# Layer 2 attention of a two-layer conditioned transformer: another order of row maxima, weighings and row sums, and an interleaved projection tail

## The edit

The row maxima run up to two pairs ahead, with the three first tiles of pair p + 2 and the last of pair p + 1 taken in pair p, spread between other work. The values are weighed in two runs of two key tiles for each pair in place of four runs of one. The turned maxima go to bank 6 in place of bank 4. The sums over the keys are taken for two pairs (four heads) at once, in four groups of 32 output partitions in place of two of 64, and `part_sum` has two buffers. In the projection stage the value tiles stand between the query and key tiles, GpSimd normalises the last sequence's outputs from tile 6 on in place of tile 8, and the four tiles of the output projection, the transposes, the gate and the first maxima are interleaved. On VectorE the first maxima (`start1_dve`) move behind the projection, and the normalisation and gate of the last sequence are spread over pairs 1 to 4. ScalarE copies the turned maxima after the second of the four exponentials in place of the fourth. Not shown in the diff are the last sequence's end, which moves to other banks, the four small stores of the sums in place of two, and renamed arguments.

```diff
@@ -530,8 +531,6 @@
 
         def max_scores_pe(b, p, q):
             n = b * PAIRS + p
-            if q == 0 and n > 0:
-                nc.tensor.wait_ge(a1["shift_row"], n)
             if n * QT + q > 0:
                 nc.tensor.wait_ge(a1["max"], n * QT + q)
             for odd in range(2):
@@ -541,10 +540,15 @@
             mm.then_inc(a1["max_scores"], 1)
 
         def turn_shift_pe(b, p):
-            nc.tensor.wait_ge(a1["shift_col"], b * PAIRS + p + 1)
+            n = b * PAIRS + p
+            nc.tensor.wait_ge(a1["shift_col"], n + 1)
+            if p == 1:
+                nc.tensor.wait_ge(a1["shift_row"], n)
+            elif p > 1:
+                nc.tensor.wait_ge(a1["raw"], n - 1)
             for q in range(QT):
                 for odd in range(2):
-                    mm = nc.tensor.matmul(PS[odd_rows(odd), 4, q * P:(q + 1) * P], shift_col[:, odd, q, :],
+                    mm = nc.tensor.matmul(PS[odd_rows(odd), 6, q * P:(q + 1) * P], shift_col[:, odd, q, :],
                                           ident16[:, :], start=True, stop=True)
             mm.then_inc(a1["shift_turned"], 1)
 
@@ -571,7 +575,9 @@
         def weigh_pe(b, p, kt):
             n = b * PAIRS + p
             nc.tensor.wait_ge(a1["exp"], n * QT + kt + 1)
...
-            if kt == 0 and n > 0:
+            if kt == 0 and p + 1 < PAIRS:
+                nc.tensor.wait_ge(a1["shift_row"], n + 2)
+            elif kt == 0:
                 nc.tensor.wait_ge(a1["raw"], n)
             for odd in range(2):
                 h = 2 * p + odd
@@ -580,56 +586,48 @@
             if kt == QT - 1:
                 mm.then_inc(a1["pv"], 1)
 
-        def sums_pe(b, p):
-            nc.tensor.wait_ge(a1["part_sum"], b * PAIRS + p + 1)
-            where = one_first[:, :] if p == 0 else one_at[:, PAIRS - p:PAIRS - p + HD1]
-            for odd in range(2):
-                mm = nc.tensor.matmul(PS[odd_rows(odd), 7, :], where, part_sum[:, odd, :],
-                                      start=(p == 0), stop=(p == PAIRS - 1))
+        def sum_row(p, odd):
+            return (2 * (p % 2) + odd) * QW
+
+        def sums_pe(b, quad):
+            nc.tensor.wait_ge(a1["part_sum"], b * PAIRS + 2 * quad + 2)
+            where = one_first[:, :] if quad == 0 else one_at[:, QUADS - quad:QUADS - quad + QW]
+            for two in range(2):
+                for odd in range(2):
+                    row = sum_row(two, odd)
+                    mm = nc.tensor.matmul(PS[row:row + QW, 7, :], where, part_sum[two][:, odd, :],
+                                          start=(quad == 0), stop=(quad == QUADS - 1))
             mm.then_inc(a1["sums"], 1)
 
         def attn1_pe(b):
-            nc.tensor.wait_ge(p1["lo"], (b + 1) * NS)
-            if b > 0:
-                tokens_pe(b - 1)
-            max_scores_pe(b, 0, 0)
-            max_scores_pe(b, 0, 1)
-            if b > 0:
-                gate_pe(b - 1)
-            max_scores_pe(b, 0, 2)
-            max_scores_pe(b, 0, 3)
-            turn_shift_pe(b, 0)
-            nc.tensor.wait_ge(a1["v_sbuf"], (b + 1) * 2 * QT)
             for p in range(PAIRS):
-                after, before = p + 1 < PAIRS, p > 0
                 scores_pe(b, p, 0)
-                if before:
-                    weigh_pe(b, p - 1, 2)
                 shift_scores_pe(b, p, 0)
-                if after:
-                    max_scores_pe(b, p + 1, 0)
                 if b > 0 and p == 0:
                     nc.tensor.wait_ge(g["logits"], b)
                 scores_pe(b, p, 1)
                 shift_scores_pe(b, p, 1)
-                if before:
+                if p + 1 < PAIRS:
+                    max_scores_pe(b, p + 1, 3)
+                if p > 0:
+                    weigh_pe(b, p - 1, 2)
                     weigh_pe(b, p - 1, 3)
-                if after:
-                    max_scores_pe(b, p + 1, 1)
+                if p + 2 < PAIRS:
+                    max_scores_pe(b, p + 2, 0)
                 scores_pe(b, p, 2)
                 shift_scores_pe(b, p, 2)
-                if after:
-                    max_scores_pe(b, p + 1, 2)
-                weigh_pe(b, p, 0)
-                if after:
-                    max_scores_pe(b, p + 1, 3)
+                if p + 1 < PAIRS:
+                    turn_shift_pe(b, p + 1)
                 scores_pe(b, p, 3)
                 shift_scores_pe(b, p, 3)
+                if p + 2 < PAIRS:
+                    max_scores_pe(b, p + 2, 1)
+                weigh_pe(b, p, 0)
                 weigh_pe(b, p, 1)
-                if before:
-                    sums_pe(b, p - 1)
-                if after:
-                    turn_shift_pe(b, p + 1)
+                if p > 0 and p % 2 == 0:
+                    sums_pe(b, p // 2 - 1)
+                if p + 2 < PAIRS:
+                    max_scores_pe(b, p + 2, 2)
             weigh_pe(b, PAIRS - 1, 2)
...
@@ -659,57 +657,55 @@
                 exponentials(p, 1)
                 if p > 0:
                     copy_out(p - 1)
-                if b > 0 and p == 1:
+                if b > 0 and p == 3:
                     gate_act(b - 1)
+                if p + 1 < PAIRS:
+                    copy_shift(p + 1)
                 exponentials(p, 2)
                 exponentials(p, 3)
-                if p + 1 < PAIRS:
-                    copy_shift(p + 1)
             copy_out(PAIRS - 1)
 
+        def maximum_dve(b, p, q):
+            n = b * PAIRS + p
+            nc.vector.wait_ge(a1["max_scores"], n * QT + q + 1)
+            nc.vector.tensor_reduce(negm[:, n % 2, :, q], PS[:, 4:6, :], AX.X, ALU.max, negate=True)\
+                .then_inc(a1["max"], 1)
+
+        def column_dve(b, p):
+            n = b * PAIRS + p
+            if n > 0:
+                nc.vector.wait_ge(a1["shift_turned"], n)
+            nc.vector.wait_ge(a1["max"], (n + 1) * QT)
+            nc.vector.tensor_scalar(shift_col[:, :, :, 0], negm[:, n % 2, :, :], 1.0 / SHIFT_UNIT, None, ALU.mult)\
+                .then_inc(a1["shift_col"], 1)
+
         def attn1_dve(b):
-
-            def maximum(p, q):
-                n = b * PAIRS + p
-                nc.vector.wait_ge(a1["max_scores"], n * QT + q + 1)
-                nc.vector.tensor_reduce(negm[:, n % 2, :, q], PS[:, 4:6, :], AX.X, ALU.max, negate=True)\
-                    .then_inc(a1["max"], 1)
-
-            def column(p):
-                n = b * PAIRS + p
-                if n > 0:
-                    nc.vector.wait_ge(a1["shift_turned"], n)
-                nc.vector.wait_ge(a1["max"], (n + 1) * QT)
-                nc.vector.tensor_scalar(shift_col[:, :, :, 0], negm[:, n % 2, :, :], 1.0 / SHIFT_UNIT, None, ALU.mult)\
-                    .then_inc(a1["shift_col"], 1)
 
             def total(p):
                 n = b * PAIRS + p
                 nc.vector.wait_ge(a1["half_sum"], 2 * n + 2)
-                if n > 0:
-                    nc.vector.wait_ge(a1["sums"], n)
-                nc.vector.tensor_tensor(part_sum, half_sum[0], half_sum[1], ALU.add).then_inc(a1["part_sum"], 1)
-
-            for q in range(QT):
-                maximum(0, q)
-            column(0)
+                nc.vector.wait_ge(a1["sums"], n // 2)
+                nc.vector.tensor_tensor(part_sum[p % 2], half_sum[0], half_sum[1], ALU.add).then_inc(a1["part_sum"], 1)
+
             for p in range(PAIRS):
-                after = p + 1 < PAIRS
-                if after:
-                    maximum(p + 1, 0)
-                    maximum(p + 1, 1)
+                if p + 1 < PAIRS:
+                    maximum_dve(b, p + 1, 3)
+                    column_dve(b, p + 1)
                 if p > 0:
                     total(p - 1)
-                if after:
-                    maximum(p + 1, 2)
-                    maximum(p + 1, 3)
-                    column(p + 1)
-                if b > 0 and p == 0:
+                if p + 2 < PAIRS:
+                    maximum_dve(b, p + 2, 0)
+                    maximum_dve(b, p + 2, 1)
+                if b > 0 and p == 1:
                     norm_stats_dve(3, b - 1, lambda b, q: xs[:, q, :])
...
+
         def where1(n):
 
             cc, q = n // QT, n % QT
@@ -931,36 +934,65 @@
                                           start=(c == 0), stop=(c == C - 1))
                 mm.then_inc(a1["v"], 1)
 
+            def turn(m):
+                nc.tensor.wait_ge(p1["qn"], b * NS + m + 1)
+                if m >= 2:
+                    nc.tensor.wait_ge(p1["f"], b * NS + m - 1)
+                for pr in range(G8 // 2):
+                    mm = nc.tensor.transpose(PS[:, 4 + m % 2, pr * P:(pr + 1) * P],
+                                             qn1[m % 2][:, pr * P:(pr + 1) * P], ident[:, :])
+                mm.then_inc(p1["tr"], 1)
+
             nc.tensor.wait_ge(ln[2].hT, (b + 1) * C)
-            for n in range(NS + 3):
-                if n < NS:
-                    q = n % QT
-                    if n >= 4:
```

(191 more changed lines are left out.)

## What the kernel has to compute

```python
def _L1_cond_ref(x, t, ...):                      # x: (4, 512, 256), H, HD = 16, 64
    h = _ln(x, ln1_g, ln1_b) + shift
    qkv = (h @ Wqkv.T).reshape(b, n, 3, H, HD)
    q = _ln(qkv[:, :, 0].transpose(0, 2, 1, 3), qn_g, qn_b)
    k = _ln(qkv[:, :, 1].transpose(0, 2, 1, 3), kn_g, kn_b)
    v = qkv[:, :, 2].transpose(0, 2, 1, 3)
    scores = jnp.einsum('bhnd,bhmd->bhnm', q, k) / jnp.sqrt(jnp.float32(HD))
    attn = jax.nn.softmax(scores, axis=-1)
    o = jnp.einsum('bhnm,bhmd->bhnd', attn, v)
    x = x + o.transpose(0, 2, 1, 3).reshape(b, n, H * HD) @ Wout.T
    gate = jax.nn.softmax(x.reshape(-1, d) @ Wgate.T, axis=-1)
    ...   # each of 8 experts takes its 512 best tokens through its own two layers
```

## Baseline

| | before |
|---|---|
| median of 3 runs | 1585.93 us (1585.72 to 1586.85) |
| profiled execution, its own time | 1585.03 us |
| its span | 1583.2 us |
| busy: PE, PEld | 1297.7 us (82%), 679.1 us (43%) |
| busy: DVE, ACT, POOL | 840.2 us (53%), 668.8 us (42%), 501.0 us (32%) |
| mean granted TensorE clock | 0.921 |
| chain that ended last | PE 61%, DVE 12%, issue 12%, ACT 5%, POOL 4%, DMA 3% |

### One profiled run, no edit

One profiled execution on the slowest core, in us unless ns is written; L12 is line 12 of the kernel. 1 busy time (PEld: TensorE's weight loads), 2 busy tenths in 40 slices (PEclk: granted clock), 3 DMA queues, 4 the chain that ended last, 5 costly groups with the idle time before them and its releaser, 6 DMA issues.

```text
span 1583.2 us, 21231 instructions
## 1 busy us (share of the span) xinstructions
PE 1297.7 (82%) x6420; PEld 679.1 (43%) x6424; DVE 840.2 (53%) x1642; ACT 668.8 (42%) x1296; POOL 501.0 (32%) x493
## 2 busy tenths in 40 slices
PE   5199969996999698898898888988898888716996
PEld 3054544454456344552234522452235422404785
DVE  5077338624862585284557365736565554384340
ACT  2087328644843683154445244524444343001321
POOL 1153215322522350033436044343335243001322
PEclk9599979997999798998999899999999999857998
DMA  7800260044006202000002000200011002200643
GB/s 233 98 1 0 55 67 0 0 76 44 0 0 98 22 1 82 0 0 1 1 1 55 14 14 1 55 14 15 1 34 21 14 28 79 82 0 26 189 137 76
DMA packets 45165, 64.66 MB, mean 41 GB/s; under 512 B 3362, under 2 KB 40050, under 8 KB 44324
## 3 DMA queue, kind: packets, MB, share of 16 engines
q1 hardware_dynamic: 41572, 57.40, 16.9%
q0 software_dynamic: 3520, 6.37, 1.8%
HBM read 51.00 MB, written 12.75 MB: 40 GB/s over the span
## 4 chain that ended last, share of the span: by engine, by line
PE 61%; DVE 12%; issue 12%; ACT 5%; POOL 4%; DMA 3%; SPq 1%; DVEq 0%; ACTq 0%; POOLq 0%
PE PS L369 7%; PE PS L384 6%; PE PS L578 6%; PE PS L558 5%; PE PS L1274 4%; PE PS L941 4%; PE PS L1256 4%; DVE negm L675 3%; PE PS L800 3%; PE PS L882 3%; PE PS L888 3%; PE PS L360 3%; DMA k_stack<-pen_rows 3%; ACT ring L428 2%; PE PS L539 2%
## 5 line engine op out<-in xcount | busy, mean ns | idle before, releaser
L428 ACT ACTIVATE ring<-ring,negmax 128x512 f32<-128x512 f32 x256 | 182.2, 713 | 123.6 <-DVE negmax L457 123.1
L675 DVE TENSOR_REDUCE negm<-PS 128x2 f32<-128x1024 f32 x128 | 156.7, 1224 | 145.7 <-PE PS L539 145.7
L457 DVE CUSTOM_DVE_ANT_0 ring<-PS,kl_stack 128x512 f32<-128x512 f32 x256 | 165.8, 685 | 100.4 <-PE PS L360 97.9
L369 PE MATMUL PS<-ident,ring 128*128 128x128 f32 x1024 | 143.5, 286 | 13.3 <-ACT ring L428 10.9
L369 PEld LDWEIGHTS PS<-ident,ring 128*128 128x128 f32 x1024 | 115.6, 146 | 84.9 <-ACT wq1buf L416 28.6
L726 POOL TENSOR_TENSOR kl_stack<-q_stack 128x1024 f32<-128x1024 f32 x32 | 75.1, 2347 | 207.9 <-ACT q_stack L649 140.0
L360 PE MATMUL PS<-k_stack,q_stack 97*128 (+1 forms) x256 | 77.0, 409 | 71.6 <-DMA k_stack<-pen_rows 68.7
L493 POOL TENSOR_SCALAR kl_stack<-vals,scale_now 128x2048 f32<-128x2048 f32 x64 | 126.3, 1974 | 13.0 <-POOL scale_now L491 13.0
L941 PE MATMUL PS<-wq1buf,hT 128*128 128x512 f32 x256 | 121.3, 602 | 4.5 <-ACT hT L274 4.5
L1037 POOL TENSOR_TENSOR ring<-w0buf,ring 128x512 f16<-128x512 f32 x64 | 74.1, 1158 | 117.6 <-ACT ring L990 117.5
L558 PE MATMUL PS<-ring 64*128 64x512 f16 x768 | 109.7, 393 | 0.6 <-ACT q_stack L649 0.6
(11 more groups left out here) (185 smaller groups left out, 2314.5 us busy)
## 6 DMA issues: line engine op xcount, KB each, us to landing
qk_parts<-ring SPq DMA_DIRECT2D x12, 512.0 KB, 2.9
q_stack<-qk_parts SPq DMA_DIRECT2D x24, 256.0 KB, 14.4
k_stack<-qk_parts SPq DMA_DIRECT2D x24, 256.0 KB, 16.1
q_stack<-inv_sums SPq DMA_DIRECT2D x6, 1024.0 KB, 9.3
q_stack<-in_L_cond_fc1s SPq DMA_DIRECT2D x4, 1024.0 KB, 5.0
q_stack<-in_L_cond_fc2s SPq DMA_DIRECT2D x4, 1024.0 KB, 7.9
k_stack<-in_L_cond_fc1s SPq DMA_DIRECT2D x4, 1024.0 KB, 5.1
k_stack<-in_L_cond_fc2s SPq DMA_DIRECT2D x4, 1024.0 KB, 8.4
```

The costliest lines, as they stand in the source:

```text
L369: mm = nc.tensor.transpose(PS[:, 4 + kt % 2, qq * P:(qq + 1) * P], probs[s.last_slot % 2][:, qq * L + kt * P:qq * L + (kt + 1) * P], ident ...
L428: nc.scalar.activation(p, p, ACT.Exp, bias=negmax[:, s.slot % 2, q:q + 1], scale=-1.0, accum_out=rsum[:, s.slot, q:q + 1]).then_inc(a0["ex ...
L457: nc.vector.tensor_tensor_reduce(probs[par][:, q * L:(q + 1) * L], PS[:, q, :], bias_ring[:, par * RB + q * L:par * RB + (q + 1) * L], -1. ...
L675: nc.vector.tensor_reduce(negm[:, n % 2, :, q], PS[:, 4:6, :], AX.X, ALU.max, negate=True)\
```

## Timing with the edit

Run time went down by 1.7%.

The changed kernel takes 1558.33 us (median of 4 runs, 1557.50 to 1558.71) against 1585.83 us before: ratio 0.9828, 95% interval 0.9811 to 0.9845. It is 27.5 us faster; 73 us were forecast, to 1513 us, and the range ended at 1540 us.

What follows compares the result with a forecast made beforehand. TensorE was taken to bound the kernel in layer 2. Savings of 38 (maxima waits), 13 (GpSimd wait), 6 (interleaving), 6 (weighing runs) and 10 (clock) made 73 us, giving 1513 us, range 1494 to 1540.

Steps and rivals of the forecast that it cites:

- 6 for changes of shape: Attention: switching between 64-row and 64-column matmuls costs some tenths of a us; one weighing run fewer per pair saves 6 us.
- Starting the normalised outputs two tiles earlier takes 13 us off the wait for GpSimd.: Output projection: TensorE's 15.5 us wait for GpSimd shrinks by 13 us, with other work also put in the gap.
- 6 for interleaving: Around the output projection: interleaving the transposes and gate takes perhaps 6 us more.
- The clock gives back 10 us.: Around the output projection: granted clock 0.83 against 1.00 inside attention; without the gap about 10 us return over three sequences.
- VectorE is about half idle, so 38 of 45.6 us of waits on maxima go.: Layer 2, rough-score matmuls: TensorE's 63 waits on row maxima total 45.6 us; 38 us should go, VectorE being half idle.
- A tile of maxima never issued straight behind the last: Row maxima sharing one pair of banks: spacing their tiles was a condition for 38 us of waits to go.
- The strongest rival that was named: In-order VectorE: totals awaiting GpSimd's half sums delay maxima, 2.5 us in 32 pairs, about 1592 us; no separate chance given.
- The sums for four heads bring nothing, as the number of matmuls stays.: Sums over the keys: still 8 matmuls for two pairs, so put at 0, though four groups of 32 might overlap more.
- One run of weighing fewer in each pair brings 6 us.: Weighing in attention: one run fewer in each of 32 pairs, about 0.2 us each, 6 us.

## Review

### Why the prediction was wrong

**The main cause.** The change gained 27.5 us (26.5 in the two profiled spans) because it shortened the four attention stages by 41.5 us together, and gave 15 us back outside them: 9.7 us in the three stretches between attention stages, 3.9 us ahead of the first and 1.4 us behind the last. The 41.5 us look like the 44 that were forecast for attention (38 for waits and 6 for changes of shape), but that is in part luck: three of each sequence's 32 tiles of rough scores now stand ahead of the stage and no longer count in it. With the old projection stage and tail put back for sequences 1 to 3 under the new attention, the kernel took 1556.2 us, 29.6 us less than before. That is what the new attention is worth, with the maxima moved out of it counted, against the 44 forecast. The other 29 us of the forecast, for the projection stage and the clock, did not come: this kernel and the changed one at 1558.3 us are the same within the intervals.

**"Starting the normalised outputs two tiles earlier takes 13 us off the wait for GpSimd."** This step failed: the wait went from 15.5 to 14.5 us. Starting two tiles earlier was judged without asking when the last one ends. GpSimd works through its splits and normalisations in order, at 1.15 and 1.26 us each, and is tied to the pace of the query and key tiles. The three more value tiles that the change put between those tiles, and the new wait told below, delay it by more than the earlier place brings: the last normalisation ended 60.2 us after the start of the projection in the changed kernel (868.73 against 808.48) and 53.5 us after it before (871.63 against 818.15). The wait stayed the same because TensorE, with more value tiles ahead of it, also came to the output projection later: 55.5 us after the same start, in place of 48.4. With the start moved from tile 6 to tile 4 alone the waits fell from 14.5 to 0.5 us and the kernel took 1536.9 us, 21.5 us less.

**What the forecast did not see at all.** The second value tile moved from behind tile 7 to behind tile 4, into the bank that the sums hold until VectorE has inverted them, a single instruction of 3.35 us. TensorE waited 3.6 us for it at each of three places, 10.9 us in all, and the matmuls behind it ran at half speed (3.65 in place of 1.88 us). With the value tiles moved back a little, and nothing else, the kernel took 1536.0 us, 22.3 us less; with both repairs it took 1520.0 us, 38.3 us less, within 7 us of the time forecast. These two placements are thus as large as most of the gap of 45 us to the forecast, but coming near 1513 us is partly luck, as other terms were off both ways. Against the kernel with the old projection stage and tail, the repaired ones are worth 36.2 us (1556.2 to 1520.0), where 29 were forecast as 13 for the wait, 6 for interleaving and 10 for the clock; what part interleaving has in it stays open, as the earlier normalisation was not run in the old order. The Trainium skill, "VectorE: DVE Perf Modes", section "First, the fixed hardware budget", says that a reciprocal is an iterative divide with a repeat count of 8. In the trace it is slow: 3.35 us for 128 x 512 elements, where a multiplication of the same size took 0.69 us.

**"The clock gives back 10 us."** It gave nothing back: the mean granted clock of the profiled execution fell from 0.921 to 0.909. With the two levels of 1.0 and 0.5 of full speed, that is an estimate of 250 us of the span at the lower level before ((1 - 0.921) x 2 x 1583.2 us) and 283 us after. Busy time of each engine in the changed kernel, then the granted clock and DMA, in the stretch around the output projection and in two of 10 us at the start of sequence 1's attention:

```profile
870.00:910.00 40.00, 35.77 (x195) 20.81 (x193) 19.57 (x21) 10.10 (x13) 5.85 (x3) 0.84 0.04 14
...
894.00:904.00 10.00, 8.62 (x48) 2.69 (x44) 5.83 (x4) 4.57 (x5) 2.34 (x1) 0.54 0.00 0
904.00:914.00 10.00, 10.00 (x72) 3.41 (x72) 7.27 (x7) 5.93 (x8) 4.71 (x2) 1.00 0.01 2
```

The kernel before had a like stretch there:

```profile
896.00:906.00 10.00, 7.06 (x40) 2.22 (x38) 5.04 (x5) 3.82 (x4) 0.39 (x1) 0.51 0.00 0
```

The term rested on the gap before the output projection going, and it stayed. When it did go, with the earlier normalisation alone, the clock was 0.915 to 0.922 in four runs, at most what it was before (0.920 to 0.923). A clock of 0.54 is almost the lower of the two levels, 1.2 and 2.4 GHz. It stands behind waits of 0.98 and 1.33 us on maxima that are taken one straight after another, seven ahead of the first scores where there were four; before, with waits of 1.33 and 1.32 us, it was 0.51. So this low stretch is not new, and the forecast took no account of it. The same seven maxima stand ahead of the first scores of sequence 0, where 3.9 us were lost; but they are not the whole of it. There TensorE waited longer for a transpose than before (1.53 against 0.92 us), and the value tile behind it took 3.62 us, where before four took 7.10 us together:

```profile
712.19 1.09 PE L942 MATMUL PS<-ident,w0buf 128*128 128x128 f32 x4 [1.53 <-DVE w0buf L1064]
...
714.63 3.62 PE L932 MATMUL PS<-wq1buf,hT 128*128 128x512 f32 x4
```

**"VectorE is about half idle, so 38 of 45.6 us of waits on maxima go."** This term was sized wrong: the waits fell by 21.1 us, to 24.5. Of the 45.6 us, 11.9 stood ahead of the first scores of the four sequences, where maxima follow each other straight, and 33.7 inside the attention stages; after, it is 10.6 and 13.9. "A tile of maxima never issued straight behind the last" is not what the changed kernel does: there are more of them at the start of each sequence, and two in its first pair, where 1.3 us are still lost each time. Inside sequence 0 the step held: it gained 13.7 us and shows no such wait once its first pair is over. In sequences 1 to 3, VectorE also normalises and gates the sequence before, which the change spreads over four pairs, and the gain is 9.1 to 9.5 us each. VectorE in the changed kernel, in the fifth pair of sequence 1, and TensorE's wait for it:

```profile
932.71 1.23 DVE L671 TENSOR_REDUCE negm<-PS 128x2 f32<-128x1024 f32 x1 [0.78 <-PE PS L538]
933.85 3.41 DVE L250 TENSOR_SCALAR xn<-w0buf,mv,rstd 128x256 f32<-128x256 f32 x4
937.18 1.21 DVE L671 TENSOR_REDUCE negm<-PS 128x2 f32<-128x1024 f32 x1
```

```profile
936.20 0.38 PE L571 MATMUL PS<-shift_row,spread_row 64*128 64x512 f16 x2
938.45 0.39 PE L538 MATMUL PS<-ring 64*128 64x512 f16 x2 [1.87 <-DVE negm L671]
```

Four normalising instructions (subtract the mean, multiply) of 128 x 256 elements, 3.41 us, stand between two maxima. The kernel before had the same four behind the last maximum of a pair, and its steps from pair to pair stayed at 11.43 us. Busy time by stretches of 10 us shows VectorE near its limit there, and not in sequence 0. The columns are PE, PEld, DVE, ACT and POOL; the first line is of sequence 0, the second of sequence 1:

```profile
762.00:772.00 10.00, 10.00 (x76) 3.39 (x74) 6.72 (x8) 6.23 (x8) 4.71 (x2) 1.00 0.00 0
```

```profile
934.00:944.00 10.00, 8.13 (x64) 2.79 (x62) 8.62 (x10) 4.26 (x6) 4.75 (x2) 1.00 0.01 2
```

The strongest rival that was named was that VectorE, working in order, holds the maxima back behind a total that waits for GpSimd's half sums, at 2.5 us in each of 32 pairs (80 us, which on 1513 gives 1593 us). It was right in kind only: what held the maxima back was the normalisation and gate of the sequence before, in about four pairs of eight in three sequences, at 0.2 to 2.0 us a pair over the same pairs of sequence 0. The step that failed is the estimate of VectorE's room from one stretch of sequence 0, and with it the place of that work between two maxima. No run moved it elsewhere, so that it is the cause rests on the waits in the trace.

**"The sums for four heads bring nothing, as the number of matmuls stays."** This step failed too, and the other way. Matmuls on four groups of 32 output columns took 0.13 us each where those on two groups of 64 took 0.26 us. With the sums taken by pair again, and all else as changed, the kernel took 1562.6 us, 4.3 us more. The saving on TensorE is larger (16 us as 128 recorded matmuls at 0.13 us each), but much of it falls in pairs that wait for VectorE anyway. Some of the 4.3 us are differences in the stretches between attention stages that this edit does not explain.

**"One run of weighing fewer in each pair brings 6 us."** Right in kind and too small, as the change makes two runs of four, two fewer: eight weighing matmuls in one run took 1.87 us, and 2.04 us as two runs of four. That is 0.17 us a run, with two merges in each of 32 pairs, an estimated 11 us.

### What to carry to other kernels

When work is moved earlier on one engine, work out when its last piece ends, from the pace of that engine's whole queue, and check what each moved matmul's bank still holds. A shared bank with one slow reader (here a 3.35 us reciprocal) turns a harmless order into a stall. Judge the spare time of a helper engine in the busiest repetition, where side work is spread in, and not in the cleanest one.

### What the runs showed of the hardware that was not expected

Matmuls with 32 output columns, in four groups, overlapped twice as far as those with 64 in two: 0.13 against 0.26 us each, though each record lasts 0.60 us either way. The Trainium skill, "TensorE: Matmul & The Clock Gate", section "Measured speedup vs the span model", reports a speedup of 2.38 from three groups of 32 columns side by side. The runs here agree in kind: recorded matmuls with 128 output columns took 0.47 us each (121.2 us for 256), 3.6 times the 0.13 us.

A wait of 3.6 us was followed by four matmuls that took 3.65 us in place of 1.88 us, and one of 4.8 us by a group of 5.55 in place of 3.62 us, so that each of these two stalls cost 1.4 to 1.5 times its own length. What exactly sets the moment at which the clock comes back stays open: with nearly equal work ahead of it, the first step from pair to pair of a sequence took between 9.53 and 11.48 us in these runs.
